# More filler products in layer 0's own products, the fifth expert's sum behind the key norms, key sums in bank 0

## The diff under test

Three edits, all in `window` and its helpers:

1. In the own products of layer 0 PE issues three fillers after task 3 and after task 7, where it had none, and five instead of two after tasks 9 and 13. The two after task 5 stay. In the normalising loop the four fillers ahead of the last scores (m = 8) go; two each stand ahead of the spreads of m = 3 and m = 4 instead.
2. DVE adds expert 5 after the last pair's multiply and the key norms (m = 6) instead of after pair 1. PE's wait for this sum moves from ahead of its key sums to ahead of the memory's first product (L1053), which overwrites bank 5.
3. The key sums go to bank 0 instead of bank 5, on PE and on DVE.

```diff
@@ window, PE
                         own_0(w, n)
+                        if n in (3, 7):
+                            keep_warm(3, bank[0])
                         if n % 4 == 1 and n >= 5:
-                            keep_warm(2, bank[0])
+                            keep_warm(2 if n == 5 else 5, bank[0])
                             variance(w, 0, n // 4 - 1)
...
-                    if moe and m == PAIRS[0] + 1:
-                        keep_warm(4, bank[0])
+                    if moe and m in (3, 4):
+                        keep_warm(2, bank[0])
...
                     if m == 5 and tail:
-                        if moe:
-                            added(t - 1, 5)
                         key_norms(t)
...
                     pe.wait_ge(kn_ok, t + 1)
+                    if moe:
+                        added(t - 1, 5)
...
-                    last = mm(bank[5][:, q:q + 1], QS[:, q * P:q * P + P], one[:], start=True, stop=True)
+                    last = mm(bank[0][:, q:q + 1], QS[:, q * P:q * P + P], one[:], start=True, stop=True)
@@ key_norms and window, DVE
-                link(TS(rv[:], bank[5][:, 0:4], 4e-24, None, ALU.max))
+                link(TS(rv[:], bank[0][:, 0:4], 4e-24, None, ALU.max))
...
-                    if m == 1 and moe:
-                        add_expert(t - 1, 5)
...
                     if m == PAIRS[0] - 1 and tail:
                         key_norms(t)
+                    if m == PAIRS[0] - 1 and moe:
+                        add_expert(t - 1, 5)
```

## The program it belongs to

```python
for W, a_s, a_d, bg, R, g, b in layers:            # widths 3 -> 64 -> 128 -> 64
    h = _gat(x, src, dst, W, a_s, a_d, bg)          # 4 heads, neighbours j-1, j, j+1
    x = gelu(_layer_norm(h + x @ R, g, b))
x = _layer_norm(x.reshape(Bb * Tt, J * 64) @ fpW + fpb, fng, fnb)
...
h = concatenate([pose, txt], axis=1)
# attention: q = l2norm(silu(conv(proj2(ln(h))))); h += mem_fwd(q) @ w_out.T
h = h + attn(_layernorm(h))
# experts: all eight computed, the two best by the router weighted and added
h = h + ffn(_layernorm(h))
```

## The kernel as it stood

| | |
|---|---|
| median of 3 runs | 4637.22 us (4636.6 to 4638.68) |
| profiled execution, its own time | 4643.92 us |
| span of that execution, first to last instruction | 4642.1 us |
| mean granted TensorE clock over the span | 0.968 of full speed |
| PE busy, share of the span | 90% |
| DVE busy | 74% |
| ACT busy | 56% |
| POOL busy | 14% |

### One profiled run, no edit

One profiled execution on the slowest core, in us unless ns is written; L12 is line 12 of the kernel. 1 busy time (PEld: TensorE's weight loads), 2 busy tenths in 40 slices (PEclk: granted clock), 3 DMA queues, 4 the chain that ended last, 5 costly groups with the idle time before them and its releaser, 6 DMA issues.

```text
span 4642.1 us, 61543 instructions
## 1 busy us (share of the span) xinstructions
PE 4199.4 (90%) x22568; PEld 1907.3 (41%) x22568; DVE 3448.4 (74%) x7239; ACT 2593.5 (56%) x3929; POOL 627.7 (14%) x746
## 2 busy tenths in 40 slices
PE   4988999999899999999999999999999999999988
PEld 1233443434344343344434434343444434444345
DVE  3678777778777778777778777787777778777762
ACT  2545556555565655556555565655556555565643
POOL 2201111011110201111011110201111011110100
PEclk8899999999999999999999999999999999999999
DMA  2000000000000000000000000000000000000000
GB/s 89 1 3 1 2 4 1 4 3 3 3 1 4 3 3 3 2 5 1 4 3 3 4 1 3 3 4 3 1 6 1 3 3 3 3 1 3 3 2 6
DMA packets 22811, 22.92 MB, mean 5 GB/s; under 512 B 3378, under 2 KB 21818, under 8 KB 22122
## 3 DMA queue, kind: packets, MB, share of 16 engines
q1 hardware_dynamic: 22506, 18.93, 1.3%
HBM read 14.72 MB, written 4.19 MB: 4 GB/s over the span
## 4 chain that ended last, share of the span: by engine, by line
PE 69%; DVE 16%; ACT 9%; issue 5%; POOL 1%; SPq 0%; DMA 0%; DVEq 0%; ACTq 0%; POOLq 0%
PE bank L881 12%; PE bank L834 9%; PE bank L951 8%; PE bank L942 8%; PE bank L718 5%; PE bank L851 3%; PE bank L792 3%; PE bank L872 2%; PE bank L837 2%; PE bank L781 2%; PE bank L730 2%; PE bank L868 2%; DVE X L1919 2%; PE bank L854 2%; DVE Ho L2068 2%
## 5 line engine op out<-in xcount | busy, mean ns | idle before, releaser
L1342 ACT ACTIVATE X<-bank,bgc 128x512 f32<-128x512 f32 (+1 forms) x624 | 418.9, 671 | 495.9 <-PE bank L881 424.4
L1919 DVE TENSOR_TENSOR X<-X,bank 128x1024 f32<-128x1024 f32 (+2 forms) x432 | 483.3, 1139 | 220.0 <-PE bank L762 111.6
L1296 ACT ACTIVATE X<-X,c_vec 128x1024 f32<-128x1024 f32 (+2 forms) x432 | 495.3, 1173 | 250.4 <-DVE X L1919 248.6
L942 PE MATMUL bank<-XT,c_w 128*128 128x512 f32 x1024 | 536.7, 638 | 88.6 <-ACT SQ L1378 80.2
L951 PEld LDWEIGHTS bank<-c_w,SQ 128*128 128x128 f32 x4096 | 488.1, 192 | 89.3 <-issue 70.0
L951 PE MATMUL bank<-c_w,SQ 128*128 128x128 f32 x4096 | 510.0, 277 | 0.0
L834 PE MATMUL bank<-R,c_W 64*128 64x512 f32 (+1 forms) x832 | 457.2, 630 | 32.2 <-ACT R L1326 30.0
L545 POOL TENSOR_TENSOR R<-X 128x512 f32<-128x512 f32 (+1 forms) x208 | 254.8, 1228 | 1601.6 <-PE bank L834 830.2
L881 PE MATMUL bank<-R,c_C 128*128 128x512 f32 (+1 forms) x832 | 455.5, 629 | 0.0
L868 PE MATMUL bank<-X,WR 64*128 64x512 f32 (+1 forms) x832 | 448.3, 624 | 0.0
L1378 ACT ACTIVATE SQ<-bank,c_vec 128x512 f32<-128x512 f32 x512 | 343.0, 686 | 155.6 <-PE bank L942 148.7
(11 more groups left out here) (269 smaller groups left out, 6692.5 us busy)
## 6 DMA issues: line engine op xcount, KB each, us to landing
c_w<-in_w SPq DMA_DIRECT2D x2, 2048.0 KB
out<-Ho SPq DMA_DIRECT2D x32, 128.0 KB, 1.9
c_fpW<-in_fpW SPq DMA_DIRECT2D x1, 3200.0 KB
X<-in_x SPq DMA_DIRECT2D x34, 75.0 KB, 2.0
X<-in_txt SPq DMA_DIRECT2D x32, 64.0 KB, 1.9
X<-in_sel SPq DMA_DIRECT2D x1, 600.0 KB
X<-in_sel SPq DMA_DIRECT2D x1, 300.0 KB
X<-in_raw SPq DMA_DIRECT2D x1, 256.0 KB
```

Source lines behind the costliest of these rows:

```text
L942: mm(hidden_bank(e, m), w1[:, k * P:k * P + P], XT2[:], start=True, stop=True).then_inc(hid_ps, 1)
L1296: A_(dst, dst, ACT.Gelu, bias=v(f"b{l}"), scale=v(f"g{l}")).then_inc(x_ok, 1)
L1342: A_(dst, bZ[k % 2][:, 0:cols], ACT.Identity, bias=bias).then_inc(zs_ok, 1)
L1919: TT(dst, dst, b, ALU.mult).then_inc(u_ok, 1)
```

## On the chip

The edit saved 0.76% of the run time.

The changed kernel takes 4600.89 us (median of 4 runs, 4597.13 to 4605.37) against 4636.91 before (4 runs): a ratio of 0.9924, with a 95% interval of 0.9907 to 0.9942. That is 35 us less (27 to 43). It is 19 us above the forecast of 4582, 1 us above the forecast's own range (4562 to 4600) and inside the wider one of 4556 to 4612. The span of the profiled execution went from 4642.1 to 4600.6 us, 41.5 less, and the mean granted clock from 0.968 to 0.979.

What follows compares the result with a forecast made beforehand. PE, with 69% of the chain, bounds the kernel by its waits and lower clock. Gaining 4.0 us a step gives 52 over 13 steps, steps 15, 0 and 1 add 3: 4637.2 - 55 = 4582 us, range 4562 to 4600.

Steps and rivals of the forecast that it cites:

- The clean step: A step with no clock fall left: memory's first product (L1053) at 39.3 us, 234.3 behind it, 273.6 in all.
- The 2.45 us: Norm loop's end: memory's first product starts 2.45 us earlier, at 3436.3 instead of 3438.74, before the added own fillers' charge.
- The later sum of expert 5: Norm loop: pair 2 and key norms come 0.5 us earlier; the moved additions hide in DVE's 2.96 us wait.
- The own fillers' price: Own products, a step's first 17 us: twelve added fillers delay the step by 0.3 us, bounds 0 and 2.6.
- The bound of 2.6: Own products: upper bound of the twelve added fillers' cost, their whole PE time of 2.6 us a step.
- The falls that are left: Remaining clock falls: norm loop in half the steps at 1.0 us (0.5 a step), expert stretch nine in thirteen (1.25).
- No fall is left: Rival: no clock fall anywhere, expert stretch included; 273.6 us a step, 76 us less in all, 4561; chance 0.08.
- The fillers are paid: Rival: among the own products twelve fillers cost 2.6 us in each of 16 steps, no clock gained, 4679; chance 0.03.
- the first rival: The norm loop's clock falls in every step, at 2 us; 276.85 us a step, 34 us faster, 4603; chance 0.20.
- gain through the own stretch: Own products, first 17 us of a step: added fillers end the clock falls that eight of 13 steps had there.
- Those for the norm loop: Signs: pair 2 right after its spread, L1045 within 0.3 us of the key norms, L1053 at about 39.3 to 40.5.
- the first of the four signs of being wrong: Own products: PE's sums of squares start without a wait and 1 us later than before the change.

## Review

### Why the prediction was right, point by point

- *The clean step.* 39.0 us to L1053 without the own fillers' price, 234.3 behind it: the run without fillers after task 7 has 3105.81 - 3066.80 = 39.01 and 273.4 in its steps without a fall. The 2.45 us were right in sum and in parts: 1.96 with the loop's fillers alone, the other 0.48 with the later sum on top.
- *The later sum of expert 5* moved the norm loop by 0.5 us and is covered, as read from DVE's long wait. Alone it gives little, and the four fillers still stand in the way there. With the key sums in bank 0 it needs the fillers gone from that place, or in another bank, since they would write where the key sums are being read; the fillers' move needs neither of the other edits.
- *The own fillers' price* was the term that was mis-sized: 0.3 us charged, 1.05 measured (L738 at 15.6 and not 14.5). The step that failed is "The three after task 7 push own products 8 and 9 by 0.64 us, and with them the next five fillers": it counted the fillers' time and took the own products to last as long as before. They lasted 0.8 us more, because the fillers part products that ran together. The bound of 2.6 held.
- *The falls that are left.* Norm: 4 of 13 steps at 0.8 to 0.9 us, 0.26 a step and not 0.5. Expert: 13 of 13 and not nine, 1.80 and not 1.25. The step that failed is "The expert stretch is not changed and keeps its nine in thirteen": the code there is the same, but it starts at another time. Own +0.75, expert +0.55, norm -0.24 make 1.06 of the 1.15 us by which a step missed.
- *The rivals.* "No fall is left" is 4561 by the working; nothing in the change filled the expert pause, and the two runs that fill it and leave out the group after task 7 reach 4561 and 4556. "The fillers are paid" was the right mechanism in one of the four groups, at 1.05 us. The time itself lies 2 us from the first rival's 4603 and 19 from the forecast, but that rival's mechanism did not come: the norm stretch falls in four of 13 steps and not in all, at 0.8 to 0.9 us and not 2. That the two times meet is chance. That the change would gain through the own stretch was wrong as a reason: with or without these fillers the time is the same.
- *The signs.* Those for the norm loop came (L1043 0.05 us behind the key norms in step 12, L1053 at 40.07). So did half of the first of the four signs of being wrong: the second sum starts without a wait and 1.1 us later, though the last sums still wait. It marks the same step that failed, the own fillers' price.

What stays open is why a fall comes in one step and not in the next of equal work. The runs show that the code of a stretch does not decide it alone (the expert stretch falls in 13, 7, 2 or 1 of 13 steps under edits that lie ahead of it), and that filling the pause ends it; no run here set the start of a step by itself. The later sum, which shortens a step without falls by 0.5 us, can lose it again in this way: the run without the added own fillers differs from the one with the loop's fillers alone by this sum and the key sums, and is not faster (0.9923 against 0.9891), with own falls in 13 steps instead of ten and norm falls in eleven instead of three.

### What to carry to other kernels

In this kernel a filler was free only where PE waits for another engine anyway, directly ahead of that wait; among small products that share the array in different rows it costs their overlap as well, here 0.8 us beside its own 0.3. Count the falls of the clock over all steps and stretches, not only where you put the fillers: a fall that is mended in one place can come back in the next pause, so fill the pauses of a step together, or the gain can be lost. And look at what stands directly ahead of the product that three engines wait for: four fillers moved away from there brought the memory's first product 2 us earlier than in the best step of before, and alone they gained at least as much as the whole change.

### What the hardware showed unexpectedly

One filler of 0.32 us among four own products made their eight passes take 2.26 us instead of 1.46. And equal work fell in one run and held in another: the expert stretch, not touched by an edit, went from nine falls in 13 steps to 13, seven, two or one, and the same pause of 2.69 us stood ahead of a fall in one kernel and of none in the other.
